# Node and slot tables joined for three stages of a graph network, with slots filed through an extra column

**Trace summary.** How to read it: one execution, slowest core, us unless ns; L and a number is a source line. 1 busy time by engine, 2 the same in 40 slices (tenths; PEclk the granted TensorE clock), 3 DMA queues, 4 the chain that set the end, 5 groups by cost and what they waited for, 6 DMA issues and landing times. The chain is left out here.

```text
span 9532.5 us, 91495 instructions
## 1 busy us (share of the span) xinstructions
PE 3262.7 (34%) x15623; PEld 2747.7 (29%) x15623; DVE 5896.5 (62%) x17821; ACT 3244.9 (34%) x7076; POOL 6063.3 (64%) x5916
## 2 busy tenths in 40 slices
PE   6870002111114666500666635555300002333300
PEld 1320001111114666500565535555300002333300
DVE  8998977666664777500666568888444444777600
ACT  5762334333333444300333336666300001333200
POOL 0000037777776777577777767777477777777577
PEclk9985555555556888755555555555555555655555
DMA  2100551111113555411544433333111113444311
GB/s 58 43 27 14 177 167 25 25 25 25 25 22 92 162 170 161 146 44 38 179 171 171 171 112 102 108 101 103 50 45 44 45 43 97 124 124 124 96 46 40
DMA packets 462129, 844.10 MB, mean 89 GB/s; under 512 B 120721, under 2 KB 150410, under 8 KB 455390
## 3 DMA queue, kind: packets, MB, share of 16 engines
q1 hardware_dynamic: 259182, 613.12, 18.9%
q0 software_dynamic: 188496, 201.66, 10.0%
q10 hardware_dynamic: 14112, 26.10, 0.7%
HBM read 388.20 MB, written 478.02 MB: 91 GB/s over the span
## 5 line engine op out<-in xcount | busy, mean ns | idle before, releaser
L1788 POOL DMA_INDIRECT e_mine<-T,index x392 | 402.3, 1026 | 569.6 <-issue 567.2
L2271 PE MATMUL e_turned<-ident,e_own_x 128*128 128x128 f32 x196 | 54.6, 434 | 1572.1 <-ACT e_own_x L2183 1572.1
L1120 POOL DMA_INDIRECT X<-e_row,index x392 | 453.8, 1158 | 183.9 <-issue 117.7
L170 POOL IOTA lay_at<- 128x1 int32 x1 | 0.1, 133 | 839.1 <-POOLq L141 839.1
L1107 POOL DMA_INDIRECT e_other<-X,index x392 | 431.0, 1100 | 144.7 <-issue 118.8
L3452 POOL DMA_INDIRECT out_rows<-e4s_out,index x392 | 385.1, 983 | 185.3 <-issue 119.1
L2436 POOL DMA_INDIRECT G<-e_g_slot,index x392 | 385.1, 982 | 180.8 <-issue 119.1
L3432 POOL DMA_INDIRECT e4s_mine<-XA,index x392 | 414.0, 1056 | 130.9 <-issue 119.1
L2909 POOL DMA_INDIRECT X<-e_row,index x392 | 420.6, 1073 | 119.4 <-issue 117.6
L2271 PEld LDWEIGHTS e_turned<-ident,e_own_x 128*128 128x128 f32 x196 | 35.0, 217 | 1585.1 <-ACT e_own_x L2183 911.2
L2419 POOL DMA_INDIRECT e_got<-X,index x392 | 406.2, 1036 | 119.5 <-issue 119.5
(11 more groups left out here) (689 smaller groups left out, 15030.3 us busy)
## 6 DMA issues: line engine op xcount, KB each, us to landing
XA<-e_n_xa SPq DMA_DIRECT2D x49, 1056.0 KB, 5.0
SUMS<-e_state SPq DMA_DIRECT2D x49, 1056.0 KB, 5.1
e4s_n_xa<-XA SPq DMA_DIRECT2D x49, 1056.0 KB
X<-e_n_row SPq DMA_DIRECT2D x49, 576.0 KB
T<-pl_row SPq DMA_DIRECT2D x98, 272.0 KB
X<-e_n_row SPq DMA_DIRECT2D x49, 528.0 KB, 2.9
X<-pl_x ACTq DMA_DIRECT2D x98, 260.0 KB, 2.7
e_n_x<-X SPq DMA_DIRECT2D x49, 520.0 KB
```

Of the source, the lines that this page charges most:

```text
L1120: gp.indirect_dma_start(out=target[:, :], out_offset=bass.IndirectOffsetOnAxis(ap=index_of(g, s, 2, n, j), axis=0), in_=row[:, h, j, :] if ...
L1788: gp.indirect_dma_start(out=mine[:, h, j, :], out_offset=None, in_=g.T0[:, :], in_offset=bass.IndirectOffsetOnAxis(ap=index_of(g, s, 0, n, ...
```

**Starting point.**

| | before |
|---|---|
| median of 3 runs | 9551.1 us (9548.09 to 9553.09) |
| the profiled execution | 9534.26 us, its span 9532.5 us |
| GpSimd (POOL) busy | 6063.3 us (64%) |
| VectorE (DVE) busy | 5896.5 us (62%) |
| TensorE (PE) busy | 3262.7 us (34%) |
| ScalarE (ACT) busy | 3244.9 us (34%) |
| DMA | 844.10 MB, 462129 packets, mean 89 GB/s |

**Reference program.**

```python
x = _layernorm(x + _L0_gnn_ref(x, W, c, edge_index))             # hyperbolic attention, by src
x = _layernorm(x + _L1_gnn_ref(x, src, dst, W1_1, W2_1, W1_2, W2_2))
    # h = relu(conv(x)); out = conv(h);  conv: x@W1 + segment_sum(msg, dst)
    # msg = (x[src]@W1 + x[src]*x[dst]@W2) * norm
x = _layernorm(x + _L2_gnn_ref(x, edge_index, W, att_src, att_dst, bias))   # 4 heads, softmax over dst
x = _layernorm(x + _L3_gnn_ref(x, edge_index, edge_attr, batch0, W, a))     # softmax over dst, both ways, own loop
```

**Patch.** G2, X2 and X3 become tables that hold the rows of the nodes, then those of the slots, then those of the 128 fixed slots. A node that owns edges is read from its slot's row in place of its own. For that each row of T0 and X1 has one more column, which holds the row's place in the joined tables: at first the node's own number, stored over the whole of T0 during the sort, and then, for nodes that own slots, the slot's number, filed by 393 indirect DMAs of one word for each partition (100 during `factors`, 293 during `place`). `place` stores its rows into T0 without that column. The first attention and the first convolution gather the column with the rows, pass it on to X1, and put it into the index that later stages gather by. The scatters into G2, X2 and X3 are gone; one direct store for each table writes the fixed slots' rows.

```diff
+def node_rows(table, n):
+    return table[bass.ds(n * NODES, NODES), :].rearrange("(p j) k -> p j k", p=P)
+
+def file_homes(gp, g, first, last, done):
+    words = g.T0.rearrange("n (k a) -> (n k) a", a=1)
+    for t in range(first, last):
+        gp.indirect_dma_start(out=words, out_offset=bass.IndirectOffsetOnAxis(ap=g.home_row[:, t:t + 1], axis=0),
+                              in_=g.slot_at[:, t:t + 1], in_offset=None,
+                              bounds_check=NP * (D + 5) - 1, oob_is_err=False).then_inc(done, 16)
...
 # lay_out_edges
+                    if s == 1:
+                        v.tensor_scalar(g.home_row[:, 0:T], scat[s][:, :], D + 5, D + 4, ALU.mult, ALU.add)
+                        v.tensor_scalar(g.home_row[:, T:], row, D + 5, D + 4, ALU.mult, ALU.add)
...
 # factors
+            @block.gpsimd
+            def _(gp):
+                file_homes(gp, g, 0, HOMES_EARLY, homed)          # HOMES_EARLY = 100
+                gp.wait_ge(homed, 16 * HOMES_EARLY)
...
 # place
-                        sp.dma_start(chunk_rows(g.T0, c2.n, D + 4), flat(row[:, c2.slot, :, :])).then_inc(stored[c2.slot], 16)
+                        sp.dma_start(node_rows(g.T0, c2.n)[:, :, 0:D + 4], row[:, c2.slot, :, :]).then_inc(stored[c2.slot], 16)
...
+            @block.gpsimd
+            def _(gp):
+                file_homes(gp, g, HOMES_EARLY, T, homed)
+                gp.wait_ge(homed, 16 * (T - HOMES_EARLY))
+                file_homes(gp, g, T, T + 1, fix_homed)
+                gp.wait_ge(fix_homed, 16)
...
-                        a.dma_start(chunk_rows(g.X1, n, D + 1), flat(x1[:, h, :, :])).then_inc(x1_stored[h], 16)
+                        a.dma_start(chunk_rows(g.X1, n, D + 2), flat(x1[:, h, :, :])).then_inc(x1_stored[h], 16)
...
 # sort_edges
+                    for m in range(CH):
+                        b = m % 4
...
+                        gp.tensor_copy(blank_rows[:, b, :, D + 4], node[:, m, :]).then_inc(numbered, 1)
+                        gp.wait_ge(numbered, 5 + m)
+                        gp.dma_start(chunk_rows(g.T0, m, D + 5), flat(blank_rows[:, b, :, :])).then_inc(home_stored[b], 16)
...
 # attend_edges, kind "heads": the scatter is gone, the fixed slots' rows are stored directly
-                    if scatter:
+                    if scatter and kind == "edge":
...
+                    sp.dma_start(target[FIXED:ROWS, :], row[:, FIX.slot, 0, :]).then_inc(closed, 16)
...
 # attend_edges0
+                    v.tensor_copy(home[:, bass.ds(n * J, J)], mi[:, :, HOME])
+                    v.tensor_copy(g.index[s][:, 1, bass.ds(n * J, J)], ot[:, :, HOME])
...
+                        v.tensor_copy(row[:, h, :, D + 1], home[:, bass.ds(n * J, J)])
...
 # convolve_edges1
-                def reload(c0, c1):
-                    if c0:
-                        n, h = c0.n, c0.slot
-                        sp.wait_ge(filed[h], c0.k * 16 * J)
-                        sp.nop(nofuse=True)
-                        sp.dma_start(flat(g2_slot[:, h, :, :]), slot_rows(g.G2S, n)).then_inc(reloaded[h], 16)
-                stages(sp, NCH, RING, 1, reload)
+                sp.dma_start(g.G2[FIXED:ROWS, :], fix_g2[:, 0, :]).then_inc(closed, 16)
...
-                def scatter(c0, c1):
-                    if c1:
-                        n, h, k = c1.n, c1.slot, c1.k
-                        gp.wait_ge(reloaded[h], (k + 1) * 16)
-                        gp.nop(nofuse=True)
-                        for j in range(J):
-                            gp.indirect_dma_start(out=g.G2[:, :],
-                                                  out_offset=bass.IndirectOffsetOnAxis(ap=index_of(g, s, 2, n, j), axis=0),
-                                                  in_=g2_slot[:, h, j, :], in_offset=None,
-                                                  bounds_check=NP - 1, oob_is_err=False).then_inc(filed[h], 16)
-                unrolled(NCH, 1, scatter)
...
+                    v.tensor_copy(g.index[s][:, 1, bass.ds(n * J, J)], got[:, h, :, D + 1])
...
 # convolve_edges2
-                    if c[6]:
-                        n, h, k = c[6].n, c[6].slot, c[6].k
-                        gp.wait_ge(close.sem, close.after(n, "row"))
-                        gp.wait_ge(row_copied.sem, row_copied.after(n))
-                        gp.nop(nofuse=True)
-                        for j in range(J):
-                            gp.indirect_dma_start(out=g.X2[:, :],
-                                                  out_offset=bass.IndirectOffsetOnAxis(ap=index_of(g, s, 2, n, j), axis=0),
-                                                  in_=row[:, h, j, :], in_offset=None,
-                                                  bounds_check=NP - 1, oob_is_err=False).then_inc(filed[h], 16)
-                unrolled(NCH, SKEW, body)
...
+                unrolled(NCH, 0, body)
...
 # gnn_kernel
-    g.T0 = dram("T0", NP, D + 4)
-    g.X1, g.G2, g.X2, g.B2, g.X3 = dram("X1", NP, D + 1), dram("G2", NP, D), dram("X2", NP, D + 8), dram("B2", NP, D), dram("X3", NP, D + 2)
...
+    g.T0, g.X1, g.B2, g.XA = dram("T0", NP, D + 5), dram("X1", NP, D + 2), dram("B2", NP, D), dram("XA", NP, 2 * D + 4)
+    g.G2, g.X2, g.X3 = dram("G2", ROWS, D), dram("X2", ROWS, D + 8), dram("X3", ROWS, D + 2)
+    g.G2S, g.X2S, g.X3S = (table[SLOTS:FIXED, :] for table in (g.G2, g.X2, g.X3))
```

More of the change, by code:

```diff
@@ L31 @@
 PAD_KEY = NP - 1
+SLOTS = NP
+FIXED = NP + EP
+ROWS = FIXED + P
+HOMES_EARLY = 100
 SKIP = 1 << 20
@@ L157, in lay_out_edges @@
         ends, at, at_f = sb("lay_ends", [1, 2]), sb("lay_at", [P, 1], I32), sb("lay_at_f", [P, 1])
+        slot = sb("lay_slot", [P, T + 1], I32)
         fix = [sb(f"lay_fix{s}", [P, 6]) for s in range(ORDERS)]
@@ L171, in _ @@
                 gp.memset(ends[:, :], -1.0).then_inc(const, 1)
+                gp.iota(slot[:, 0:T], pattern=[[1, T]], base=SLOTS, channel_multiplier=T).then_inc(const, 1)
+                gp.iota(slot[:, T:], pattern=[[1, 1]], base=FIXED, channel_multiplier=1).then_inc(const, 1)
             @block.sync
             def _(sp):
-                sp.wait_ge(const, 2)
+                sp.wait_ge(const, 4)
                 for s in range(ORDERS):
@@ L197, in _ @@
                                                     words[:, s, w, :].rearrange("p (q m r) -> p r m q", q=4, r=4)))
-                v.wait_ge(const, 2)
+                v.wait_ge(const, 4)
                 v.tensor_copy(at_f[:, :], at[:, :])
+                v.tensor_copy(g.slot_at[:, :], slot[:, :])
                 for s in range(ORDERS):
@@ L429, in factors @@
         asked = []
+        homed = sem("fa_homed")
         with nc.Block() as block:
+            @block.gpsimd
+            def _(gp):
+                file_homes(gp, g, 0, HOMES_EARLY, homed)
+                gp.wait_ge(homed, 16 * HOMES_EARLY)
             @block.vector
@@ L563, in sb @@
             return ctx.enter_context(nc.sbuf_tensor(f"pl_{label}", shape, dt))
-        xin, row, x1 = sb("x", [P, 4, GROUP, D]), sb("row", [P, 4, GROUP, D + 4]), sb("x1", [P, 4, GROUP, D + 1])
+        xin, row, x1 = sb("x", [P, 4, GROUP, D]), sb("row", [P, 4, GROUP, D + 4]), sb("x1", [P, 4, GROUP, D + 2])
         centred, squares, small = sb("centred", [P, 4, GROUP, D]), sb("squares", [P, 2, GROUP, D]), sb("small", [P, 4, 4, GROUP])
         loaded, stored, x1_stored = (sem.quad(f"pl_{q}") for q in ("loaded", "stored", "x1_stored"))
-        ones = sem("pl_ones")
+        ones, homed, fix_homed = (sem(f"pl_{q}") for q in ("ones", "homed", "fix_homed"))
         shifted, spread = Engine(sem("pl_shifted"), "shift centre"), Engine(sem("pl_spread"), "sum var inverse")
@@ L720, in sort_edges @@
             by_node = ps("pr_by_node", [P, GROUP // 2, 2 * STATS])
-            loaded, const, blank, made = (sem(f"sort_{q}") for q in ("loaded", "const", "blank", "made"))
+            node, blank_rows = sb("sort_node", [P, CH, GROUP], I32), sb("sort_blank_rows", [P, 4, GROUP, D + 5])
+            home_stored = sem.quad("sort_home_stored")
+            loaded, const, blank, made, numbered = (sem(f"sort_{q}") for q in ("loaded", "const", "blank", "made", "numbered"))
             compared = [Engine(sem(f"sort_compared{s}"), "swap low high") for s in range(ORDERS)]
@@ L775, in _ @@
                     gp.memset(words[:, :, 2, IN_E:], 0.0).then_inc(const, 1)
+                    gp.iota(node[:, :, :], pattern=[[NODES, CH], [1, GROUP]], base=0, channel_multiplier=GROUP).then_inc(const, 1)
+                    for b in range(4):
+                        gp.memset(blank_rows[:, b, :, :], 0.0).then_inc(numbered, 1)
+                    gp.wait_ge(const, 5)
+                    for m in range(CH):
+                        b = m % 4
+                        gp.wait_ge(numbered, 4 + m)
+                        if m >= 4:
+                            gp.wait_ge(home_stored[b], 16 * (m // 4))
+                        gp.tensor_copy(blank_rows[:, b, :, D + 4], node[:, m, :]).then_inc(numbered, 1)
```

(78 more changed lines are left out.)

41 lines of the change are left out of this document (10 added, 31 removed).

**Predicted.** GpSimd, issuing one indirect DMA per 128 rows, was taken to pace the edge stages: 9,551 − 525 − 310 − 100 + 10 + 145 + 10 + 5 = 8,786 us. Predicted 8,790 us, range 8,660 to 8,950.

**Outcome.** Faster: a run takes 5.3% less time than it did.

| | before | after |
|---|---|---|
| median of the runs | 9549.6 us (4 runs, 9542.63 to 9553.09) | 9047.36 us (4 runs, 9037.07 to 9049.87) |
| the profiled execution, its span | 9534.26 us, 9532.5 us | 9037.07 us, 9035.4 us |
| GpSimd busy | 6063.3 us | 5319.3 us |
| VectorE busy | 5896.5 us | 5930.2 us |
| DMA packets, those under 512 B | 462129, 120721 | 526115, 215725 |

The ratio is 0.9473 (95% interval 0.9456 to 0.9489): about 502 us less. The forecast was 8,790 us, and its range ended at 8,950.

What follows compares the result with a forecast made beforehand.

Steps and rivals of the forecast that it cites:

- The tail: First convolution: its GpSimd scatter is a tail of its own, 560 us, of which about 525 us go.
- The second convolution: GpSimd paces all its 1,090 us; with only gathers left, TensorE 670 and VectorE 634 limit it: 780 us, 310 less.
- the ways to end slower: Clogged DMA queues: row stage 1,200 us; second convolution, bound by its VectorE-ScalarE-TensorE chain, saves only 100: about 9,760; slower 0.02.
- The heads stage: VectorE, busy 1,001 of 1,200 us, becomes the bound at once when scatters go: 100 us less.
- GpSimd is saturated here too: Heads stage: GpSimd was taken as saturated, as in the second convolution, before VectorE becomes the bound; 100 us less.
- The row stage: Row stage of 285 us: 272-byte T0 stores, eight times as many, and 293 filings make it 430 us, +145.
- 20 and 60 ns: Row stage: engine time per short T0 piece, 20 from the gather queue; DMA alone needs some 330 us, or about 670.
- The filings: 393 four-byte scatters: 100 beside the factors, say +10 us; 293 beside the row stage, 380 us or more.
- The blank T0 table in the sort: Stored during the sort, where GpSimd and DMA are nearly idle but VectorE is 0.96 busy: +10 us.
- the copies of the home column: Extra copies cost VectorE little in stages that GpSimd bounds: +5 us.

**Why the prediction was too low by 257 us.**

The main cause of the measured 502 us is the end of a serial tail: in the first convolution GpSimd alone scattered 392 columns of slot rows when the other engines had nearly nothing left to do. With that tail alone left out of the kernel before, it took 9,036.9 us, as much as the whole change within the intervals. The other savings, 166 us in the second convolution and 23 in the heads stage, were paid back by 193 us in the row stage and 19 in the factors.

- **The tail was taken at 525 us, and measured 511** by the stages, 506 with it alone left out. Right, and for the stated reason: an engine that works alone gives back all its time.
- **The second convolution was put at 780 us, and took 911.** This is the largest miss. That GpSimd paced the stage before was right: VectorE waited 265 of 700 us for gathered rows. The step that failed is the term for what is left once GpSimd no longer paces it. The forecast named the next limits (TensorE 670 us busy, VectorE 634) and that the engines wait on each other, but put 110 us on top for those waits without following them, and 240 were there (against TensorE's 629 us busy after the change, 280). The forecast named that chain only among the ways to end slower. It is a loop: VectorE closes a chunk and reduces the norms, ScalarE takes a root before it copies, TensorE turns and multiplies, VectorE waits. With ScalarE's roots moved behind its copies, and nothing else changed, the stage fell to 782 us. That this lands on the 780 of the forecast is chance: TensorE was busy 570 us there and not the 670 that the forecast had built on, and its idle time was still 212 us. So this order of work accounts for 129 us, faster multiplications included. What the waits that are left hang on was not tried.
- **The heads stage was to lose 100 us, and lost 23.** The failed step is "GpSimd is saturated here too", as far as it was meant to say that GpSimd held the stage. GpSimd was full, with gaps of 0.3 us between its instructions, but VectorE, busy 1,003 of 1,242 us, already set the step of 22.7 us a chunk, and with half of GpSimd's instructions gone it was 23.0. VectorE had waited for gathered rows three times, 16 us in all. The 23 us came after the last chunk. Leaving 100 us of VectorE additions out of the kernel before made the stage 64 us shorter, with all of GpSimd's instructions in place; out of the kernel after, 103 us shorter.
- **The row stage was to take 430 us, and took 480.** The mechanism was right, that T0 rows in 272-byte pieces make DMA the bound of a stage whose DMA was already 0.82 busy. Without the filings the stage takes 448 us, 4.6 us a chunk or 73 us of 16 engines. Before, 384 pieces of some 2 KB a chunk filled 0.82 of 287 us on 16 engines for 98 chunks, which is 100 ns each; less 256 of these, 47 us are left for 1,024 short ones, an estimate of 46 ns each if the engines are full. The forecast worked with 20 and 60 ns and took 430 us between the two ends, but its ends of 330 and 670 us do not come out of its rows: the other two thirds of a DMA 0.83 busy for 285 us (158 us) and 100,352 short pieces spread over 16 engines give about 283 us with 20 ns a piece and 534 with 60. Its 430 us amount to 43 ns, so the pieces were missed by 18 us only. The 20 ns were the gather queue's time for one row. They were no price for these pieces: that queue's packets hold four rows each (188,496 packets for 5,880 instructions of 128 rows), about 80 ns a packet, while each short piece of T0 is a packet of its own.
- **The filings were counted as hidden beside this, and cost 32 us there**, and +19 in place of +10 in the factors. This is the larger part of the row stage's miss of 50. With whole rows stored they held the stage at 426 us by themselves: 293 issues at 1.4 us are 410. So the row stage has two independent bounds that both exceed the 287 us of its VectorE work.
- **The blank T0 table in the sort cost nothing** (905 us in both; forecast +10), nor did the copies of the home column (1,583 against 1,586 us; forecast +5). GpSimd and DMA had room in the sort, as forecast.

The Trainium skill's page "DMA: Bandwidth & Descriptors", section "Specifications", gives 512 bytes and more as the transfer size for line rate. The trace agrees in kind: with 272-byte pieces the row stage ran at 166 to 177 GB/s, and with pieces of 2,208 bytes in their place at 277. Those pieces also left no gaps between rows, so the agreement is not a test of the length alone.

**What to carry to other kernels.**

An engine's gaps of a constant 0.3 us do not show that it paces a stage: look whether the others wait for what it delivers. VectorE waited for gathered rows 33 times in 700 us of the stage that GpSimd paced, and three times in all of the one that it did not. When the bound of a stage is to be taken away, follow one chunk around the in-order engines and sum that loop; the largest busy time is only a lower bound. And a store that leaves a column out turns one contiguous piece for each partition into as many pieces as rows, which has to be priced by packets of that kind and not by those of another queue.

**What the runs showed of the hardware.**

- GpSimd's indirect DMAs of one kind do not always take the same time. One-word filings took 1.14 us beside a VectorE busy 277 of 287 us, and 0.98 us each after its work was done (the run with whole rows stored). In the factors of the same run, with DMA only 0.02 busy, they took 1.15 us, so DMA traffic is not what stretched them there. In the heads stage of the kernel before the gathers took 1,100 ns in the mean (up to 3.2 us for one), and 1,002 ns when VectorE had 100 us less to do. But they took 1,002 ns in the kernel after too, beside a VectorE busy 0.82 of the stage, so its busy share alone does not set the length. The Trainium skill's page "GPSIMD Engine Reference", section "1. Specifications", says that GpSimd's SBUF interfaces are shared with VectorE and contended by VectorE instructions with two SBUF inputs, of which the additions left out were some. The filings, and the gathers with those additions left out, agree in direction; whether that is the mechanism was not tested.
- The products of TensorE in the second convolution do not always take the same time. With ScalarE's square roots moved behind its copies, one group of 16 in order of time was

```profile
4600.97 1.98 PE L3248 MATMUL e_result<-w_conv,e_both_t 128*128 128x64 f32 x16
```

where the same group in the kernel after took 3.65 us. Over the whole stage the 800 of them compare so, in the kernel after and with the roots moved:

```profile
L3248 PE MATMUL e_result<-w_conv,e_both_t 128*128 128x64 f32 x800 | 182.7, 423 | 0.0
L3248 PE MATMUL e_result<-w_conv,e_both_t 128*128 128x64 f32 x800 | 156.5, 377 | 0.3 <-ACT e_both_t L3125 0.3
```

The granted clock of the stage is 0.60 with the roots moved and 0.59 in the kernel after, a mean between the two levels of 0.5 (1.2 GHz) and full speed (2.4 GHz). TensorE's busy time in the stage fell from 629 to 570 us, so the faster multiplications can account for some 60 of the 129 us that the stage became shorter, an estimate. Why part of them ran faster was not tried.
- Filings of one word for each partition cost GpSimd 1.10 us each, a little more than gathers of whole rows (0.96 to 1.07 us): what GpSimd pays for such a DMA does not shrink with the bytes.
